# First attention unit scored, and the learned products made, ahead of the slot attention; a shorter gate chain

### Which function is being tuned?

```python
# x: 2 x 1024 x 512; every core has one of the two batches in full, and owns 256 of its rows
xn = layernorm(x)
s = attn0(xn)                    # 32 heads of 128, 8 key/value heads, rotary, band |i-j| < 128 masked out
# the gated feed-forward part of layer 0
query = xn @ Wq.T
rq, rk = query @ Wr.T, aux_keys @ Wr.T
router = rq @ rk.T / sqrt(48) + log_rel
top_idx = top_k(router, 8)       # 8 of 128 slots
w = softmax((query . aux_keys[top_idx]) / sqrt(64) + log_rel[top_idx])
aux_out = (w @ aux_values[top_idx]) @ Wvd.T @ Wvu.T
norm_var = log1p(var(xn)) / (mean(log1p(var(xn))) + 1e-6)      # mean over both batches
learned = gelu(xn @ Wu1.T + bu1) @ Wu2.T + bu2
u = clip(norm_var * 0.5 + sigmoid(learned) * 2.5, 0, 5)
gate = sigmoid(gate_w1 * clip((u - 0.5) / 1.5, 0, 1) + gate_bias)
gate = where(gate < 0.05, 0, gate)
x = x + s * silu(xn + gate * aux_out)
# layer 1: layernorm, causal attention with 32 heads of 16, a feed-forward part with sixteen rank-16
# updates folded into its weight matrix ("weff" in the kernel), and the same x + s * silu(g)
```

### What was edited?

On TensorE, the sum for the mean of the logarithms, the folds, `scores(0)` and the learned products are put in other places, and some PSUM banks are swapped: the slot-weight transposes go to banks 4 and 5, since unit 0's scores are in banks 0 and 1. The fourth fold stands behind `scores(0)`, and lump 5 behind the learned products. On VectorE, `hn` is made right after the slot maximum; GELU's last operation comes behind one fold; the second key copy's low part moves from the first stage into unit 2; unit 0's mask and maximum stand between the gated sums. The gate's chain has seven operations where it had eleven: tanh reads the learned products from PSUM, with scale and bias from a small tile of halved scalars, the constant 1.25 is part of `hn`, and threshold and product are one operation. ScalarE makes unit 0's exponent inside its loop over the gated tiles. `stat` is allocated in a place of its own, with padding where it was.

```diff
--- before.py
+++ after.py
@@ -83,6 +83,7 @@
         rstd0 = sbuf(ctx, "rstd0", [P, NBATCH * NT])
         half_norm = sbuf(ctx, "half_norm", [P, NBATCH * NT])
         cs1 = sbuf(ctx, "cs1", [P, NT, 2 * D1])
+        stat = sbuf(ctx, "stat", [P, 3, 4])
         xts = ExitStack()
         with xts:
             xT_hi = sbuf(xts, "xT_hi", [P, EC, S], R)
@@ -175,7 +176,7 @@
                 probs = sbuf(phb, "probs", [P, 3, KEYS])
                 pT_hi = sbuf(phb, "pT_hi", [P, 2, NT - 1, CQ], R)
                 pT_lo = sbuf(phb, "pT_lo", [P, 2, NT - 1, CQ], R)
-                stat = sbuf(phb, "stat", [P, 3, 4])
+                above_pT = sbuf(phb, "above_pT", [P, 12])
                 oT_hi = sbuf(phb, "oT_hi", [P, GQ * P], R)
                 oT_lo = sbuf(phb, "oT_lo", [P, GQ * P], R)
                 v_hi = sbuf(phb, "v_hi", [P, NT, 2 * D0], R)
@@ -824,14 +825,16 @@
 
             M, O, TA, TB = 7, 6, 4, 5
 
-            WEFF_BANKS = (O, 2, 3, O)
+            WEFF_BANKS = (2, 3, O, 2)
 
             def weff(c):
 
                 if c == 0:
                     pe.wait_ge(s["mix_scaled"], 2)
-                elif c < EC - 1:
-                    pe.wait_ge(s["z_ready"], c)
+                if c < 2:
+                    pe.wait_ge(s["z_ready"], c + 1)
+                elif c == 2:
+                    pe.wait_ge(s["half_norm_ready"], 1)
                 else:
                     pe.wait_ge(s["weff_done"], 1)
                 for k in range(2):
@@ -902,47 +905,24 @@
                                 xT(c, 512 * h, 512 * h + 512), c == 0, c == EC - 1)
                 last.then_inc(s["z_psum"], 1)
                 if h == 0:
+                    pe.wait_ge(s["ln_done"], 1)
+                    pe.matmul(bank(O)[:, 0:2], pr_ones[:], pr_sm[:, 6 * NBATCH * NT:6 * NBATCH * NT + 2],
+                              start=True, stop=True).then_inc(s["ln_sum_psum"], 1)
                     lump(3)
-            weff(0)
             lump(4)
-            for c in range(1, EC):
+            for c in range(3):
                 weff(c)
-            pe.wait_ge(s["att_exp"], 1)
-            for t in range(NT):
-                last = pe.matmul(psum[:, t // 4, (t % 4) * P:(t % 4 + 1) * P], sc[:, t, :], ident[:],
-                                 start=True, stop=True, is_transpose=True)
-            last.then_inc(s["eT_psum"], 1)
-            pe.wait_ge(s["weff_done"], EC)
-            pe.wait_ge(s["ln_done"], 1)
-            pe.matmul(bank(O)[:, 0:2], pr_ones[:], pr_sm[:, 6 * NBATCH * NT:6 * NBATCH * NT + 2], start=True, stop=True)\
-                .then_inc(s["ln_sum_psum"], 1)
-            lump(5)
-            pe.wait_ge(s["gelu_out"], 1)
-            pe.wait_ge(s["half_norm_ready"], 1)
-            for t in range(NT):
-                last = pe.matmul(psum[:, O, t:t + 1], zt[:, t * P:(t + 1) * P], wu2_c[:], start=True, stop=True)
-            last.then_inc(s["learned_psum"], 1)
-            pe.wait_ge(s["eT_done"], 1)
-
-            def aux(t):
-
-                if t >= 4:
-                    pe.wait_ge(s["g0_lin"], t - 3)
-                pe.matmul(bank(2 + t % 4), eT[:, t, :], auxvu[:], start=True, stop=True).then_inc(s["aux_psum"], 1)
-
-            for t in range(NT // 2):
-                aux(t)
-            for t in range(NT // 2, NT):
-                aux(t)
 
             def scores(t):
 
                 g, qi, j = unit_of(t)
+                if t == 0:
+                    pe.wait_ge(s["att_in"], 1)
                 pe.wait_ge(s["k_ready"], 2 * g + (1 if qi == 0 else 2))
                 pe.wait_ge(s["q_ready"], Q_ORDER[g, j, qi // 4] + 1)
                 need(pe, "exp_done", t - 1)
                 if t == 1:
-                    pe.wait_ge(s["g0_lin"], NT)
+                    pe.wait_ge(s["g0_lin"], NT - 2)
                 lhs = (qT_hi[:, j, qi * P:(qi + 1) * P], qT_lo[:, j, qi * P:(qi + 1) * P])
                 slots = key_slots(qi)
                 for bi, part in enumerate((slots[0:4], slots[4:])):
@@ -953,6 +933,33 @@
                     dst = psum[:, 2 * (t % 2) + bi, 0:n * P]
                     last = hilo(pe, dst, lhs, rhs)
                 last.then_inc(s["scores_ready"], 1)
+
+            scores(0)
+            weff(3)
+            pe.wait_ge(s["att_exp"], 1)
+            for t in range(NT):
+                last = pe.matmul(psum[:, 4 + t // 4, (t % 4) * P:(t % 4 + 1) * P], sc[:, t, :], ident[:],
+                                 start=True, stop=True, is_transpose=True)
+            last.then_inc(s["eT_psum"], 1)
+            pe.wait_ge(s["gelu_out"], 1)
+            pe.wait_ge(s["weff_done"], 3)
+            for t in range(NT):
+                last = pe.matmul(psum[:, O, t:t + 1], zt[:, t * P:(t + 1) * P], wu2_c[:], start=True, stop=True)
+            last.then_inc(s["learned_psum"], 1)
+            lump(5)
+            pe.wait_ge(s["weff_done"], EC)
+            pe.wait_ge(s["eT_done"], 1)
+
+            def aux(t):
+
+                if t >= 4:
+                    pe.wait_ge(s["g0_lin"], t - 3)
+                pe.matmul(bank(2 + t % 4), eT[:, t, :], auxvu[:], start=True, stop=True).then_inc(s["aux_psum"], 1)
+
+            for t in range(NT // 2):
+                aux(t)
+            for t in range(NT // 2, NT):
+                aux(t)
 
             def transposes(t):
 
@@ -1066,7 +1073,7 @@
 
 
             for t in range(LAST + 1):
-                if t < NS:
+                if 1 <= t < NS:
                     scores(t)
                 u = oproj_at(t)
                 c, part = pv_parts(t)
@@ -1320,26 +1327,31 @@
             q_hi(3)
             act.wait_ge(s["eT_psum"], 1)
             act.activation(eT[:].rearrange("p t n -> p (t n)"),
-                           psum[:, 0:2, :].rearrange("p a n -> p (a n)"), ACT.Copy).then_inc(s["eT_done"], 1)
+                           psum[:, 4:6, :].rearrange("p a n -> p (a n)"), ACT.Copy).then_inc(s["eT_done"], 1)
+            act.wait_ge(s["learned_psum"], 1)
+            act.activation(sma[:, 1, :], psum[:, O, 0:NT], ACT.Tanh, scale=0.25, bias=sma[:, 11, 0:1]).then_inc(s["gate_exp"], 1)
             raw_copy(5)
             q_hi(4)
             act.wait_ge(s["weff_stored"], 16)
-            for k in range(2):
-                act.wait_ge(s["gate_in"], k + 1)
-                act.activation(sma[:, 1 + k, :], sma[:, 1 + k, :], ACT.Tanh, scale=0.5).then_inc(s["gate_exp"], 1)
+            act.wait_ge(s["gate_in"], 1)
+            act.activation(sma[:, 2, :], sma[:, 2, :], ACT.Tanh, scale=sma[:, 11, 1:2], bias=sma[:, 11, 2:3])\
+                .then_inc(s["gate_exp"], 1)
+
+            def exp(t):
+
+                act.wait_ge(s["negmax_ready"], t + 1)
+                need(act, "t_full", 2 * (t - 2))
+                act.activation(probs[:, t % 3, :], psum[:, 2 * (t % 2):2 * (t % 2) + 2, :]
+                               .rearrange("p a n -> p (a n)")[:, 0:KEYS], ACT.Exp, bias=stat[:, 0, t % 4:t % 4 + 1],
+                               accum_out=stat[:, 1, t % 4:t % 4 + 1]).then_inc(s["exp_done"], 1)
+
             for t in range(NT):
                 act.wait_ge(s["g0_lin"], t + 1)
                 act.activation(ex_a[:, t, :], xn[:, t, :], ACT.Tanh, scale=0.5).then_inc(s["g0_exp"], 1)
                 if t == 2:
                     q_hi(5)
-
-            def exp(t):
-
-                act.wait_ge(s["negmax_ready"], t + 1)
-                need(act, "t_full", 2 * (t - 2))
-                act.activation(probs[:, t % 3, :], psum[:, 2 * (t % 2):2 * (t % 2) + 2, :]
-                               .rearrange("p a n -> p (a n)")[:, 0:KEYS], ACT.Exp, bias=stat[:, 0, t % 4:t % 4 + 1],
-                               accum_out=stat[:, 1, t % 4:t % 4 + 1]).then_inc(s["exp_done"], 1)
+                if t == 5:
+                    exp(0)
 
             def scale(t):
 
@@ -1386,7 +1398,7 @@
                 early = t < NS and (t < 2 or t in LUMP_AT or v_step(t) is not None or oproj_at(t) is not None)
                 if t % TG == TG - 1 and g + 1 < KV0:
                     k_hi(g + 1, 0)
-                if early:
+                if early and t > 0:
                     exp(t)
                 if part == 1:
                     o_hi(c)
@@ -1561,7 +1573,6 @@
             var0(2, pr_x)
 
             sig, u, gate, ssum, coef, mx = sma[:, 1, :], sma[:, 2, :], sma[:, 3, :], sma[:, 4, :], sma[:, 5, :], sma[:, 6, :]
-            tmp = sma[:, 7, :]
             for h in range(2):
                 dve.wait_ge(s["query_psum"], h + 1)
 
@@ -1578,6 +1589,7 @@
                 .then_inc(s["router_key_done"], 1)
             dve.wait_ge(s["aux_v_psum"], 2)
             dve.tensor_copy(auxvu[:], psum[:, 3, :]).then_inc(s["aux_v_done"], 1)
+            dve.tensor_scalar(sma[:, 11, 0:3], scal_b[:, 0:3], 0.5, None, ALU.mult)
 
             dve.wait_ge(s["x0_rstd"], 3)
             dve.tensor_tensor(sm(2), rstd0[:], rstd0[:], ALU.mult)
@@ -1592,7 +1604,7 @@
             def weff_add(c):
 
                 dve.wait_ge(s["weff_psum"], c + 1)
```

(106 more changed lines are left out.)

### What does the profiler show before the change?

One profiled execution on the slowest core, in us unless ns is written; L12 is line 12 of the kernel. 1 busy time (PEld: TensorE's weight loads), 2 busy tenths in 40 slices (PEclk: granted clock), 3 DMA queues, 4 the chain that ended last, 5 costly groups with the idle time before them and its releaser, 6 DMA issues.

```text
span 1461.8 us, 25114 instructions; the slowest of 8 cores (1455.3 to 1461.8 us)
## 1 busy us (share of the span) xinstructions
PE 1408.8 (96%) x9376; PEld 1237.5 (85%) x9376; DVE 992.1 (68%) x1976; ACT 1050.1 (72%) x1847; POOL 562.1 (38%) x473
## 2 busy tenths in 40 slices
PE   4889999999999999999999999999999999999997
PEld 3568999989899998999999989898998999888554
DVE  6875667666756667666666667666566777877885
ACT  2456777877768777777677778777677778764664
POOL 2734442444325423543244325432353332644000
PEclk9999999999999999999999999999999999999899
DMA  8232110111101100210011001101111014201000
GB/s 265 64 110 78 37 30 15 51 39 35 30 21 56 41 15 23 58 44 23 23 51 44 23 19 55 44 23 30 37 51 30 18 33 129 68 1 52 2 1 15
DMA packets 34907, 65.31 MB, mean 45 GB/s; under 512 B 5346, under 2 KB 5988, under 8 KB 34404
## 3 DMA queue, kind: packets, MB, share of 16 engines
q1 hardware_dynamic: 34208, 62.99, 15.4%
q10 hardware_dynamic: 580, 0.72, 0.2%
HBM read 38.52 MB, written 3.67 MB: 29 GB/s over the span
## 4 chain that ended last, share of the span: by engine, by line
PE 83%; issue 7%; DVE 4%; SPq 2%; ACT 1%; DMA 1%; DVEq 1%; POOL 0%; POOLq 0%; ACTq 0%
PE psum L359 25%; PE psum L361 23%; PE psum L360 23%; PE psum L966 9%; SPq L575 1%; DMA swp<-raw 1%; DVE stat L1684 1%; PE psum L1170 0%; SPq L580 0%; PE psum L931 0%; DVE xn L1663 0%; ACT probs L1340 0%; ACT pT_hi L1355 0%; DVE kT_lo L1544 0%; DVE pT_lo L1699 0%
## 5 line engine op out<-in xcount | busy, mean ns | idle before, releaser
L1699 DVE TENSOR_TENSOR pT_lo<-psum,pT_hi 128x512 fp32r<-128x512 f32 (+1 forms) x512 | 295.9, 620 | 216.6 <-ACT pT_hi L1355 208.0
L1347 ACT ACTIVATE probs<-probs,stat 128x896 f32<-128x896 f32 x256 | 267.9, 1047 | 107.0 <-DVE stat L1691 106.5
L1340 ACT ACTIVATE probs<-psum,stat 128x896 f32<-128x896 f32 x256 | 259.1, 1012 | 46.7 <-DVE stat L1684 46.7
L1684 DVE TENSOR_REDUCE stat<-psum 128x1 f32<-128x896 f32 x256 | 279.5, 1092 | 8.8
L1355 ACT ACTIVATE pT_hi<-psum 128x512 fp32r<-128x512 f32 (+1 forms) x512 | 249.7, 543 | 16.0 <-PE psum L966 13.4
L359 PE MATMUL psum<-pT_hi,v_lo 128*128 128x256 f32 x896 | 250.7, 280 | 4.9 <-issue 4.9
L361 PE MATMUL psum<-pT_hi,v_hi 128*128 128x256 f32 x896 | 251.0, 280 | 0.0
L360 PE MATMUL psum<-pT_lo,v_hi 128*128 128x256 f32 x896 | 249.9, 279 | 0.0
L686 POOL TENSOR_TENSOR qT_lo<-q_f,qT_hi 128x512 fp32r<-128x512 f32 x64 | 82.9, 1296 | 412.2 <-ACT qT_hi L1266 412.2
L359 PE MATMUL psum<-kT_hi,qT_lo 128*128 128x512 f32 (+1 forms) x512 | 204.5, 399 | 0.3 <-ACT probs L1340 0.3
L361 PE MATMUL psum<-kT_hi,qT_hi 128*128 128x512 f32 (+1 forms) x512 | 187.7, 367 | 0.0
(11 more groups left out here) (226 smaller groups left out, 2739.1 us busy)
## 6 DMA issues: line engine op xcount, KB each, us to landing
swp<-raw SPq DMA_DIRECT2D x160, 128.0 KB, 2.3
w_st<-in_wq SPq DMA_DIRECT2D x32, 256.0 KB, 2.6
w_st<-in_wo SPq DMA_DIRECT2D x32, 256.0 KB, 2.7
xn<-in_x SPq DMA_DIRECT2D x2, 1024.0 KB, 10.0
w_st<-in_wk SPq DMA_DIRECT2D x8, 256.0 KB, 2.7
pr_x<-in_x SPq DMA_DIRECT2D x1, 2048.0 KB, 22.3
w_st<-in_wv SPq DMA_DIRECT2D x8, 256.0 KB, 2.6
g_scratch<-xn SPq DMA_DIRECT2D x1, 2048.0 KB, 10.2
```

Source lines behind the costliest of these rows:

```text
L1340: act.activation(probs[:, t % 3, :], psum[:, 2 * (t % 2):2 * (t % 2) + 2, :] .rearrange("p a n -> p (a n)")[:, 0:KEYS], ACT.Exp, bias=stat ...
L1347: act.activation(probs[:, t % 3, :], probs[:, t % 3, :], ACT.Copy, scale=stat[:, 2, t % 4:t % 4 + 1])\
L1684: dve.tensor_reduce(stat[:, 0, t % 4:t % 4 + 1], psum[:, 2 * (t % 2):2 * (t % 2) + 2, :] .rearrange("p a n -> p (a n)")[:, 0:KEYS], AX.X, ...
L1699: dve.tensor_tensor(pT_lo[dst], psum[:, TA + k, 0:n * P].rearrange("p (k n) -> p k n", k=n), pT_hi[dst].bitcast(F), ALU.subtract).then_inc ...
```

### What were the times without the change?

| | |
|---|---|
| time, median of 3 runs | 1463.92 us (1460.56 to 1622.06) |
| the profiled execution | 1463.65 us; span of its slowest core 1461.8 us |
| spans of the 8 cores | 1455.3 to 1461.8 us |
| TensorE busy | 1408.8 us (96%) |
| ScalarE busy | 1050.1 us (72%) |
| VectorE busy | 992.1 us (68%) |
| GpSimd busy | 562.1 us (38%) |
| chain that ended last | TensorE 83%, issue 7%, VectorE 4% |

### Did it help?

Run time stayed within half a per cent, down by 0.25%.

| | before | after |
|---|---|---|
| time, median of 18 runs each | 1464.47 us (1460.14 to 1627.30) | 1460.41 us (1457.81 to 1626.83) |
| ratio of the undisturbed runs | 1 | 0.9975, 95% interval 0.9966 to 0.9983 |
| profiled execution, its spans by core | 1455.3 to 1461.8 us | 1453.2 to 1457.5 us |
| TensorE busy, slowest core | 1408.8 us | 1407.3 us |

The change makes the kernel faster by 0.25%, 3.7 us of 1464; 7 us were forecast. In some executions one die runs at a lower clock, which makes the highest times; the ratio leaves those out.

The account below looks back on a forecast made before the run. TensorE was taken to bound the kernel from unit 1 of the first attention. Unit 1's scores about 9 us earlier, less about 2 given back, made 7 us: 1457 us from 1463.9, range 1451 to 1462 us.

Parts of the forecast that it names:

- The bound: TensorE, busy almost throughout from unit 1 of the first attention; the change is worth the idle and waiting removed before that.
- The start of the gated sums: On VectorE, the first gated sum was to start near 79 us, 6.7 us earlier, behind the copy of lump 5.
- its terms from the slot maximum to the learned tanh: First stage, from 61.3: 0.7, 3.8, 2.1, 0.6, 1.2, 1.3 and about 2 us, ending the learned tanh near 74.
- The clock: Around the gate, the granted clock of 0.68 may not improve, as short gaps remain; no time of its own given.
- The forecast's 84 us for the end of the gated products: TensorE was to leave the gated products near 84 us, with unit 0's scores already done in an idle stretch.
- Unit 1's scores: On TensorE after the gated products, these were to start about 9 us earlier.
- The forecast's way to a slower kernel: ScalarE and VectorE delay units 1 to 4 over 9 us, with a clock drop: 1467 us; slower by over 2%: 0.01.
- The give-back in units 0 to 3: Second key-residue half, 2.1 us, moves into unit 2 on nearly full VectorE; TensorE waits, costing about 2 us.

### Why was the prediction too high?

The direction was right, and the first stage came out close to the forecast, in part by misses that offset each other. The size was not right: 7 us were forecast, 3.7 came, mainly because moved buffers slowed TensorE by 2.7 us in the long stretch, the 1047 us from the end of unit 5's maximum to that of unit 224's (a unit is one query head and one row tile).

- The bound. The forecast said that TensorE is busy from unit 1 on, so that an earlier start of unit 1 is worth its full time. That holds for the order of the work: with the changed order and every other buffer at its old address, the stretch from unit 5 to unit 224 took 1046.7 to 1047.2 us on six cores, as in the kernel before.
- The start of the gated sums. Forecast near 79 us, 6.7 earlier; measured 79.63 and 6.1 earlier on the slowest cores. What sets it is ScalarE's copy of projection lump 5, behind which the second tanh and GpSimd's rotation of the query stand: from that copy to the first gated sum are 8.16 us before and 4.04 after, since the learned products and the first tanh are now done during the lump instead of behind it; the rest is that the copy itself starts about 2 us earlier. One sum of the forecast was off without effect: its terms from the slot maximum to the learned tanh add up to 73.0, not 74, and that tanh ended at 72.95 on the slowest core; the start of the gated sums hangs on the second tanh.
- The gate's shorter chain. The forecast gave it no term of its own, and in the new order it hardly has one: with the long chain there the same distance was 4.06 or 4.07 us on seven of eight cores and 5.26 on one. VectorE waits 3.3 us for the second tanh, and the saved operations ahead of it were in that wait. What the chain's operations cost depends on GpSimd more than on their number. Before, the chain started only behind the learned products, and three of its operations fell under GpSimd's rotation and took 3.50 us together, where others of that size take 0.17 each (VectorE's rows, then GpSimd's):

```profile
80.43 1.09 DVE L1643 TENSOR_SCALAR sma<-sma 128x8 f32<-128x8 f32 x1
81.60 1.15 DVE L1645 TENSOR_SCALAR sma<-sma 128x8 f32<-128x8 f32 x1
82.82 1.26 DVE L1647 TENSOR_SCALAR sma<-sma 128x8 f32<-128x8 f32 x1
...
80.23 1.26 POOL L675 TENSOR_TENSOR q_f<-raw,cosT 128x512 f32<-128x512 f32 x1
81.45 1.26 POOL L677 TENSOR_TENSOR swp<-swp,sinT 128x512 f32<-128x512 f32 x1
82.79 1.26 POOL L679 TENSOR_TENSOR q_f<-q_f,swp 128x512 f32<-128x512 f32 x1
```

  After the change the one at 77.21 takes 0.92 us and the one at 78.45 takes 1.09, where the one between, at 78.20, takes 0.17, and GpSimd's timeline has an operation under each long one, while the short one starts in the gap between them:

```profile
76.84 1.26 POOL L687 TENSOR_TENSOR qT_lo<-q_f,qT_hi 128x512 fp32r<-128x512 f32 x1 [4.10 <-ACT qT_hi L1273]
78.25 1.26 POOL L676 TENSOR_TENSOR q_f<-raw,cosT 128x512 f32<-128x512 f32 x1
```

  The long ones end when GpSimd's instruction ends (78.13 and 78.10, 79.54 and 79.51). The Trainium skill, page "SBUF — State Buffer", section "Who interferes with whom", says that a VectorE instruction in a two-port mode contends with GpSimd, that one with two SBUF inputs contends with a GpSimd instruction that reads SBUF, and that whoever issues first holds the shared ports for the whole instruction. The trace agrees: both long ones started behind GpSimd's instruction and ended with it. The forecast of "near 79" left these 1.7 us out. On all eight cores the gated sums start 0.1 us behind the end of the second of these GpSimd instructions; the one operation that the short chain saves behind the tanh does not show there, except on the core with 5.26 us, where the long chain's last operation fell under one more GpSimd instruction.
- The clock. The forecast said that the low granted clock around the gate might not improve; it did. Before, TensorE waited 3.78 us inside the gated products, and on seven of the eight cores the clock fell in that wait or behind it and lay at the lower of its two levels (1.2 instead of 2.4 GHz) for 3.4 to 6.8 us; from the first gated sum to the end of the gated products these cores took 6.1 to 7.4 us, and the one without the drop 4.51. After, that wait is 1.46 us, no core has a drop there, and the same distance is 4.85 or 4.86. The median core gained 1.35 us by it. Whether the shorter wait is what kept the clock up was not varied by itself; over all kernels that were traced, those with the old order had the drop there on 22 of 24 cores and those with the new order on none of 40. The forecast's 84 us for the end of the gated products already had only 5 us for that distance, so it nearly came true (84.48 on the slowest core) with a start 0.6 us late. Unit 1's scores then started 8.2 us earlier, where about 9 were forecast. The forecast's way to a slower kernel, a new clock drop in units 1 to 4, did not come: the clock was full from unit 0 to unit 5 on all cores.
- The give-back in units 0 to 3. Forecast about 2 us for the second key copy's low part; the lead fell by 2.4 us from unit 0 to unit 3. With that operation back in the first stage 1.0 us of it vanished; it takes 1.08 us in unit 2, since GpSimd is idle for nearly all of it, not the 2.1 that each half took in the first stage. The other 1.3 is the order of marks: unit 0's maximum now stands ahead of two gated sums. So the lead at unit 5 was 6.5 us, close to the forecast 7.
- The step that failed. The forecast took the rest of the kernel as unchanged, with no term for the one line that moves the tile `stat` (48 bytes per partition, for the maxima and sums of the softmax) out of the attention's buffers. That line is the main cause of the shortfall. It places every buffer allocated behind it 64 bytes higher, and with that move alone in the kernel before, the stretch from unit 5 to unit 224 took 1049.5 to 1049.7 us instead of 1046.7 to 1047.1; with the changed order and without the shift it was 1046.7 to 1047.2. That is 2.7 us on cores without a clock drop (2.4 between the medians of all eight), spread over the 6,909 recorded TensorE instructions of the stretch, at 0.7 ns for a transpose of the probabilities and 1.7 ns for the first product of a score group. With 64 more bytes of unused room behind the tile, the changed kernel's ratio to before was 0.9962 (0.9949 to 0.9975) instead of 0.9975 (0.9966 to 0.9983), about 5.6 us of gain instead of 3.7; the two intervals overlap a little, and the long stretch, 1047.1 to 1047.4 us on four cores, says the same without them.
- The rest. Between unit 224 and the end the median lead goes from 4.1 to 3.7 us. The cores of one run differ by 1.7 us before (161.6 to 163.3 us from unit 255 to the end) and 1.1 us after, so this half microsecond is not told from noise.

Why an address changes the pace of TensorE stays open. With only the probabilities and their transposes 64 bytes higher and all else in place, the long stretch took 1054.4 to 1054.9 us, 7.8 more than before; the products of the transposed probabilities with the values, which had not moved, went from 115.2 to about 119.1 ns, and with both moved together they stayed at 115.2. So the places of the buffers to each other matter, and a place modulo 128 bytes alone does not explain it. The section "Who interferes with whom" of the page "SBUF — State Buffer" of the Trainium skill says that TensorE never waits on another engine; whether another engine's accesses play a part here no run tells, but for the same instructions in the same order TensorE's pace was not constant.

### What carries over to other kernels?

A change that moves a buffer has two parts, the order and the addresses: look at the allocations in the diff, and compare the time of a long stretch that has the same instructions before and after, mark to mark and core by core. A difference of 0.3% that no wait shows and that grows evenly is a difference of pace: here 64 bytes took back 2.7 us of a gain of about 6. Ahead of a chain of small operations, look for what the chain waits for and what runs beside it: here the second tanh behind a copy, and two GpSimd instructions, set the end, and in the new order four operations fewer were worth 0.02 us on seven of eight cores and 1.2 on one.

### What did the runs show of the hardware?

- The start address of SBUF buffers changed the pace of TensorE instructions that were otherwise the same: 64 bytes on every buffer behind the moved tile cost 2.7 us in 1047 (0.26%), 128 bytes about 0.4, and 64 bytes on the probabilities and their transposes alone 7.8 us (0.74%).
- A VectorE operation on 128x8 elements took 0.17 us when it started with GpSimd idle, and in the rows above 0.9 to 1.3 us when it started under a GpSimd instruction on SBUF; the low part of a key copy (128x896) took 1.08 us with GpSimd idle and 2.15 with it busy.
- Around a TensorE wait of 3.78 us inside the gated products the granted clock fell to its lower level on seven of eight cores; around a wait of 1.46 us it stayed at the upper one on all eight.
- The long stretch repeats to 0.4 us in 1047 over the cores without a clock drop, while whole times on the same chip spread by over 1%: marks in a trace settle what the whole time can't.
